# Expert results of a mixture-of-experts block added to the output rows by accumulating scatters

**Profiler page.** The page is one execution under the profiler, slowest core; times in us unless marked ns, Lnnn a source line. Parts: engine busy times, 40 slices in busy tenths (PEclk is TensorE's granted clock), DMA queues, the critical chain, the costliest instruction groups (busy, mean ns, idle before and its releaser), DMA issues.

```text
span 310.7 us, 7990 instructions
## 1 busy us (share of the span) xinstructions
PE 244.5 (79%) x1897; PEld 207.2 (67%) x1898; DVE 241.0 (78%) x994; ACT 179.6 (58%) x520; POOL 192.4 (62%) x185
## 2 busy tenths in 40 slices
PE   0999999999999999630089999999999999983000
PEld 0787878777777777520068898998989989872000
DVE  3358998888888889979529988898888888867042
ACT  3246756555565665637027778787878777873000
POOL 6203577777777777787600777777777777778500
PEclk9999999999999999955559999999999999998555
DMA  7998011111111111115341322233232322191188
GB/s 224 284 342 247 19 36 37 36 35 35 35 35 35 36 35 41 42 45 143 69 121 39 89 88 87 79 93 93 80 95 77 92 80 77 45 306 43 42 279 261
DMA packets 23702, 30.90 MB, mean 99 GB/s; under 512 B 4257, under 2 KB 16802, under 8 KB 23682
## 3 DMA queue, kind: packets, MB, share of 16 engines
q1 hardware_dynamic: 14480, 18.96, 21.1%
q0 software_dynamic: 4544, 9.48, 9.2%
q10 hardware_dynamic: 4658, 2.23, 2.4%
HBM read 17.04 MB, written 13.61 MB: 99 GB/s over the span
## 4 chain that ended last, share of the span: by engine, by line
issue 34%; POOL 20%; DVE 15%; DMA 12%; PE 12%; SPq 2%; ACT 1%; POOLq 1%; DVEq 0%; ACTq 0%
POOL ybuf L1297 13%; DMA ybuf<-ys,dest 4%; POOL rstd L1243 4%; POOL slots L1264 4%; DMA cb_sb<-cb 3%; DVE rope_a L723 2%; DVE rope_b L723 2%; DMA wf<-ybuf 2%; DMA slots<-rows,slot 2%; PE bank L468 2%; DVE st L662 1%; DVE rows L859 1%; PE bank L482 1%; PE bank L494 1%; DVE seen L828 1%
## 5 line engine op out<-in xcount | busy, mean ns | idle before, releaser
L1297 POOL DMA_INDIRECT ybuf<-ys,dest x78 | 90.1, 1155 | 50.0 <-issue 26.2
L1264 POOL DMA_INDIRECT slots<-rows,slot x64 | 67.7, 1058 | 26.7 <-issue 14.0
L1188 ACT ACTIVATE hid<-bank,b1c 128x256 f32<-128x256 f32 x156 | 61.2, 475 | 38.6 <-PE bank L617 38.2
L1020 DVE SCALAR_TENSOR_TENSOR hhl<-hid,hhl 128x1024 f16<-128x1024 f32 x39 | 47.8, 1225 | 1.3
L630 PE MATMUL bank<-hhl,whl 128*128 128x256 f16 x156 | 42.5, 273 | 2.2 <-DVE hhl L1020 1.4
L615 PE MATMUL bank<-xtT,whl 128*128 128x256 f16 x156 | 43.5, 279 | 0.0
L617 PE MATMUL bank<-xtT,whl 128*128 128x256 f16 x156 | 43.4, 278 | 0.0
L616 PE MATMUL bank<-xtT,whl 128*128 128x256 f16 x156 | 43.4, 278 | 0.0
L632 PE MATMUL bank<-hhl,whl 128*128 128x256 f16 x156 | 42.5, 273 | 0.0
L631 PE MATMUL bank<-hhl,whl 128*128 128x256 f16 x156 | 42.5, 273 | 0.0
L1018 DVE TENSOR_SCALAR hhl<-hid 128x1024 f16<-128x1024 f32 x39 | 28.0, 717 | 13.5 <-ACT hid L1188 13.1
(11 more groups left out here) (133 smaller groups left out, 586.0 us busy)
## 6 DMA issues: line engine op xcount, KB each, us to landing
xt<-slots SPq DMA_DIRECT2D x39, 133.0 KB, 2.1
wf<-w SPq DMA_DIRECT2D x1, 2048.0 KB, 9.6
wf<-ybuf SPq DMA_DIRECT2D x4, 512.0 KB, 5.7
wf<-ybuf SPq DMA_DIRECT2D x8, 256.0 KB, 5.7
out<-x_sb ACTq DMA_DIRECT2D x8, 256.0 KB, 4.7
ybuf<-ys,dest POOLq DMA_INDIRECT x78
slots<-padt SPq DMA_DIRECT2D x8, 133.0 KB, 4.3
slots<-rows,slot POOLq DMA_INDIRECT x64
```

Of the source, the lines that this page charges most:

```text
L1020: nc.vector.scalar_tensor_tensor(out=hhl[:, c % 3, 1], in0=hid[:, c % 2], scalar=HS, in1=hi, op0=ALU.mult, op1=ALU.subtract).then_inc(hlo_ ...
L1188: op = nc.scalar.activation(hid[:, c % 2, k, :], ps_h[c % 2][k], ACT.Gelu, bias=b1c[:, bass.ds(e, 1), k], scale=1.0 / (XS * WS))
L1264: nc.gpsimd.indirect_dma_start(slots, bass.IndirectOffsetOnAxis(slot[:, par, a, k:k + 1], 0), rows[:, par, a, :], None).then_inc(scat[par] ...
L1297: nc.gpsimd.indirect_dma_start(ybuf, bass.IndirectOffsetOnAxis(dest[:, c % EU, a:a + 1], 0), ys[:, c % 3, a, :], None).then_inc(st_y[c % E ...
```

**Starting point.**

| what | value |
|---|---|
| time, median of 3 runs | 311.79 us (310.79 to 312.26) |
| span of the profiled execution | 310.7 us |
| PE busy | 244.5 us (79%) |
| DVE (VectorE) busy | 241.0 us (78%) |
| POOL (GpSimd) busy | 192.4 us (62%) |
| ACT (ScalarE) busy | 179.6 us (58%) |
| indirect DMA issues on POOL in the expert loop | 78, first at 171.1 us, last at 291.9 us |
| moved over the span | HBM read 17.04 MB, written 13.61 MB |

**Computes.**

```python
x = x + attention(layernorm(x))                  # 4096 rows of 128
h_in = layernorm(x)
w, ind = jax.lax.top_k(h_in @ Wr, 2)
w = jax.nn.softmax(w, axis=-1)
for e in range(8):
    y = gelu(h_in @ W1[e] + b1[e]) @ W2[e] + b2[e]
    out = out + combine[:, e, None] * y
return x + out
```

**Change tried.** The output tensor has 3840 spare rows for padding, and each slot row carries its token's number as an integer. SyncE stores `x1_sb` to the output rows in four pieces (`X1_PIECES` = 4, 8, 12, 16 sequences) during and after the attention steps. POOL's scatter goes to the output rows and adds to what they hold. A token's two results can come from any two experts, so the first tile of each expert waits until all tiles ahead of it have landed: SyncE waits for each tile's scatters, nine tiles (`DONE_LAG`) behind its loads, and counts them in `y_added`, and POOL waits for a count that it reads from a table. `ybuf`, the loads of it, the additions and the final stores are gone, and `ys` has six buffers in place of three.

```diff
+            sp.dma_start(out[TOK:OUT_ROWS, :].rearrange("(n p) c -> p n c", p=P),
+                         padt[:, 0:1, 0, 0:C].to_broadcast([P, PADS * RA, C])).then_inc(st_spare, 16)
+            sp.sem_inc(y_added, 1)
+            for first, end in zip((0, *X1_PIECES), X1_PIECES):
+                sp.wait_ge(x1_ok, end)
+                tiles = slice(NT * first, NT * end)
+                sp.dma_start(out[P * NT * first:P * NT * end, :].rearrange("(t p) c -> p t c", p=P),
+                             x1_sb[:, tiles, :]).then_inc(st_x1, 16)
...
+            def all_added(i, c):
+                sp.wait_ge(st_y[c % EU], 16 * RA * (i + c // EU + 1))
+                sp.sem_inc(y_added, 1)
...
-            with sp.Fori(0, EXPERT_TURNS) as i:
-                for c, r in enumerate(load_registers(sp, turn_rows[:, bass.ds(i, 1), 0:EU], SLOT_ROWS - TR)):
+            with sp.Fori(1, EXPERT_TURNS) as i:
+                for c, r in enumerate(load_turn(i)):
                     load_tile(i, EU + c, r)
+                    all_added(i - 1, 2 * EU + c - DONE_LAG)
...
-            for g in range(LOWS):
-                load_results(0, slice(IN_LOW * g, IN_LOW * (g + 1)), ld_low[g])
-            for m in range(EU):
-                sp.wait_ge(st_y[m], 16 * RA * len(range(m, TILES, EU)))
-            for g in range(HIGHS):
-                load_results(1, slice(IN_HIGH * g, IN_HIGH * (g + 1)), ld_high[g])
-            sp.wait_ge(st_out, 16 * HIGHS)
```

VectorE, in the table and in each tile of the loop:

```diff
+            nc.vector.tensor_tensor(other_expert[:, 1:TABLE], ex[:, 1:TABLE], ex[:, 0:TABLE - 1],
+                                    ALU.not_equal).then_inc(tab, 1)
+            nc.vector.tensor_tensor(tiles_before[:, 1:TABLE], other_expert[:, 1:TABLE], tiles_b[0:1, 1:TABLE],
+                                    ALU.mult).then_inc(tab, 1)
+            nc.vector.tensor_scalar(added_before[:], tiles_before[:], 1.0, None, ALU.add).then_inc(tab, 1)
...
-                nc.vector.tensor_tensor(is_one[:, m], xt[:, m, :, FIRST:HIGH + 1],
-                                        tile_expert[:, bass.ds(j, 1)].unsqueeze(2).to_broadcast([P, RA, 2]),
-                                        ALU.is_equal).then_inc(is_ok, 1)
-                dve.wait_ge(is_ok, j + 1)
-                nc.vector.tensor_tensor(more[:, m, :], is_one[:, m, :, 0], xt[:, m, :, WDIFF], ALU.mult).then_inc(more_ok, 1)
-                nc.vector.scalar_tensor_tensor(out=dest[:, m, :], in0=is_one[:, m, :, 1], scalar=float(TOK),
-                                               in1=xt[:, m, :, RES], op0=ALU.mult, op1=ALU.add)
+                nc.vector.scalar_tensor_tensor(out=more[:, m, :], in0=xt[:, m, :, FIRST],
+                                               scalar=tile_expert[:, bass.ds(j, 1)], in1=xt[:, m, :, WDIFF],
+                                               op0=ALU.is_equal, op1=ALU.mult).then_inc(more_ok, 1)
+                nc.vector.tensor_copy(dest[:, m, :], xt_i[:, m, :, TOKEN])
```

ScalarE and GpSimd:

```diff
-                if not isinstance(i, int) or c >= 3:
-                    act.wait_ge(st_y[(c - 3) % EU], 16 * RA * (i + (c - 3) // EU + 1))
+                if not isinstance(i, int) or c >= EU:
+                    act.wait_ge(st_y[c % EU], 16 * RA * (i + c // EU))
                 for a in range(RA):
-                    op = nc.scalar.mul(ys[:, c % 3, a, :], ps_y[:, a, :], wgt[:, c % EU, a:a + 1])
+                    op = nc.scalar.mul(ys[:, c % EU, a, :], ps_y[:, a, :], wgt[:, c % EU, a:a + 1])
...
+            added = [pool.alloc_register(f"added{m}") for m in range(EU)]
+            def tiles_added(part, i):
+                cells, first = {"head": (head_added[:], 0),
+                                "turn": (turn_added[:, bass.ds(i, 1), 0:EU], EXPERT_HEAD - 3),
+                                "tail": (tail_added[:], EXPERT_HEAD - 3 + EXPERT_TURNS * EU)}[part]
+                for positive, count in zip(added, load_registers(pool, cells, TILES, 1)):
+                    pool.reg_alu(positive, count, 1, ALU.max)
+                return {first + n: positive for n, positive in enumerate(added)}
...
                 for a in range(RA):
                     this = held(pool, j + 1)
                     pool.wait_ge(tab, TAB_STEPS)
+                    if a == 0:
+                        pool.wait_ge(y_added, before[c])
                     pool.wait_ge(ys_ok, this)
-                    nc.gpsimd.indirect_dma_start(ybuf, bass.IndirectOffsetOnAxis(dest[:, c % EU, a:a + 1], 0),
-                                                 ys[:, c % 3, a, :], None).then_inc(st_y[c % EU], 16)
+                    nc.gpsimd.indirect_dma_start(out, bass.IndirectOffsetOnAxis(dest[:, c % EU, a:a + 1], 0),
+                                                 ys[:, c % EU, a, :], None,
+                                                 compute_op=ALU.add).then_inc(st_y[c % EU], 16)
```

More of the change, by code:

```diff
@@ L26 @@
 THETA = 10000.0
-ROW = C + 5
-RES, FIRST, HIGH, WDIFF, WSECOND = range(C, ROW)
+ROW = C + 4
+TOKEN, FIRST, WDIFF, WSECOND = range(C, ROW)
 RA = 2
@@ L39 @@
 SLOT_ROWS = E * REGION + SPARE * TR
-Y_ROWS = TOK * TOPK + PADS * TR
+OUT_ROWS = TOK + PADS * TR
 XS, WS, HS = 64.0, 64.0, 16.0
@@ L51 @@
 CF_TILE = CF_TRI + E * E
-CF_RES = CF_TILE + TABLE
-CF_N = CF_RES + NT
+CF_TOKEN = CF_TILE + TABLE
+CF_N = CF_TOKEN + NT
 CB_ID, CB_MASK, CB_BEFORE, CB_ONES, CB_ID16 = 0, P, 2 * P, 3 * P, 4 * P
@@ L73, in block_kernel @@
         slots = nc.dram_tensor("slots", (SLOT_ROWS, ROW), F32, kind="Internal").ap()
-        ybuf = nc.dram_tensor("ybuf", (Y_ROWS, C), F32, kind="Internal").ap()
-        IN_LOW, IN_HIGH = 4 * NT, 2 * NT
-        LOWS, HIGHS = B * NT // IN_LOW, B * NT // IN_HIGH
+        X1_PIECES = (4, 8, 12, B)
         x_sb = sb("x_sb", [P, B * NT, C], F32)
@@ L152, in block_kernel @@
         tile_row = sb("tile_row", [1, TABLE], I32)
-        before_last = sb("before_last", [1, TABLE], F32)
-        low_tiles = sb("low_tiles", [1, EXPERT_UNROLL], F32)
-        low_count = sb("low_count", [1, EXPERT_UNROLL], I32)
+        other_expert = sb("other_expert", [1, TABLE], F32)
+        tiles_before = sb("tiles_before", [1, TABLE], F32)
+        added_before = sb("added_before", [1, TABLE], F32)
         head_experts = sb("head_experts", [1, 8], I32)
@@ L162, in block_kernel @@
         tail_rows = sb("tail_rows", [1, 8], I32)
+        head_added = sb("head_added", [1, 8], I32)
+        turn_added = sb("turn_added", [1, EXPERT_TURNS, 8], I32)
+        tail_added = sb("tail_added", [1, 8], I32)
         xt = sb("xt", [P, 6, RA, ROW], F32)
@@ L168, in block_kernel @@
         yT = sb("yT", [P, 2, TR], F32)
-        ys = sb("ys", [P, 3, RA, C], F32)
-        is_one = sb("is_one", [P, 6, RA, 2], F32)
+        ys = sb("ys", [P, 6, RA, C], F32)
         more = sb("more", [P, 6, RA], F32)
@@ L173, in block_kernel @@
         wgt = sb("wgt", [P, 6, RA], F32)
-        yb = wf[:].rearrange("p (k t c) -> p k t c", k=TOPK, c=C)
-        osum = x_sb
         bank = [ctx.enter_context(nc.psum_tensor(f"bank{i}", [P, 512], F32)) for i in range(8)]
@@ L207, in block_kernel @@
         rows_h = rows[:].bitcast(F16)
+        rows_i = rows[:].bitcast(I32)
+        padt_i = padt[:].bitcast(I32)
         xt_h = xt[:].bitcast(F16)
+        xt_i = xt[:].bitcast(I32)
         ld_x = {q: sem(f"ld_x{q}") for q in X_PIECES}
@@ L283, in block_kernel @@
         ld_xt = [sem(f"ld_xt{i}") for i in range(6)]
-        is_ok = sem("is_ok")
         dest_ok = sem("dest_ok")
@@ L297, in block_kernel @@
         st_y = [sem(f"st_y{i}") for i in range(6)]
[L298 to L302, removed]
+        y_added = sem("y_added")
+        st_x1 = sem("st_x1")
+        st_spare = sem("st_spare")
         AU = 2
@@ L362, in block_kernel @@
         WEIGHT_STEPS = {2: range(0, 1), 3: range(1, 2), 4: range(2, 3), B: range(3, 6), B + 1: range(6, 8)}
-        TAB_STEPS = 23
+        TAB_ROWS, TAB_EXPERTS, TAB_STEPS = 16, 20, 26
+        DONE_LAG = 9
         block = ctx.enter_context(nc.Block())
@@ L397, in _ @@
                              padt[:, e].rearrange("p a w -> p (a w)")).then_inc(st_tail, 16)
-            sp.wait_ge(tab, TAB_STEPS)
+            sp.wait_ge(tab, TAB_ROWS)
             first_rows = load_registers(sp, head_rows[:, 0:EU], SLOT_ROWS - TR)
@@ L412, in load_tile, with load_turn @@
                              slots[bass.ds(r, TR), :].rearrange("(p a) w -> p (a w)", a=RA)).then_inc(ld_xt[c % EU], 16)
+            def all_added(i, c):
+                sp.wait_ge(st_y[c % EU], 16 * RA * (i + c // EU + 1))
+                sp.sem_inc(y_added, 1)
+            def load_turn(i):
+                cells = turn_rows[:, bass.ds(i, 1), 0:EU] if not isinstance(i, int) else turn_rows[:, i:i + 1, 0:EU]
+                return load_registers(sp, cells, SLOT_ROWS - TR)
             for c, r in enumerate(first_rows):
                 load_tile(0, c, r)
-            with sp.Fori(0, EXPERT_TURNS) as i:
-                for c, r in enumerate(load_registers(sp, turn_rows[:, bass.ds(i, 1), 0:EU], SLOT_ROWS - TR)):
```

(89 more changed lines are left out.)

**After the run.** Slower: a run takes 11.3% more time than it did.

The kernel after takes 347.5 us (median of 4 runs, 346.06 to 349.91) against 312.01 us before; the ratio is 1.113, 95% interval 1.107 to 1.118. It is slower by about 35 us, where 302 us (291 to 319) were forecast. The profiled execution took 347.52 us with a span of 345.6 us. Two kernels of the experiments had runs over 1.5% longer than their fastest one, and their ratios leave these runs out.

A forecast was written before the change was run, and what follows sets the result against it. The prediction took PE (TensorE) to set the expert loop's pace, about 3.05 us a tile, with POOL hardly trailing. It summed 311.8 - 16.6 (tail) - 5 (collision) + 9 (order) + 3 (register loads) = 302 us, range 291 to 319.

The forecast's parts named there:

- a tail of 16.6 us: After the expert loop: reading, adding and storing second results behind the last landing, 310.7 - 294.1 = 16.6 us, would be removed.
- a collision of 5 us: Near the loop's end, at 271.86: a landing of 6.71 us during read-back of first results; removing it saves about 5 us.
- the order of the experts: At seven changes of expert: first add waits for earlier landings, 2.3 us each, 16 us in all; 9 us reach the end.
- register loads: On POOL (GpSimd): register loads and waits, six counts a turn, cost about 3 us more.
- the strongest way to the other side: Rival: accumulating scatters 0.25 us longer on each of 78, landings of 6 us; POOL sets pace, about 325 us; slower 0.24.
- The deeper result buffers: In the expert loop: they let POOL's lag reach some 5 us before others wait.
- GpSimd would win time back: In the expert loop: POOL can win back 0.15 to 0.5 us a tile after the waits at changes of expert.
- the three terms for the loop: In the sum: collision removed -5 us, order of the experts +9 us, POOL's register loads and waits +3 us.

**Why the prediction was wrong.**

**The main cause.** An accumulating scatter holds GpSimd for 1.65 us on average where a plain one of the same 128 rows takes 1.15 us. 78 of them make 38.8 us more of GpSimd, which had hardly any room. The kernel after with the accumulating taken out, and all else of it kept, took 307.37 us against 347.5 us; the kernel before with the accumulating put in, and early zeros for it to add to, took 346.68 us (one run) against 312.32 us.

The profiled executions before and after differ by 34.9 us: 38.8 us of longer scatters, 15.5 us of waits at the changes of expert, 1.3 us of later start, less 8.0 us of other waits between scatters and 12.6 us of tail behind the last one. (These make 35.0, which is the 34.9 within rounding.)

**The step that failed.** The sum took off a tail of 16.6 us and a collision of 5 us, and added 9 us for the order of the experts and 3 us for register loads: 311.8 - 16.6 - 5 + 9 + 3 = 302 us. It has no term for a longer scatter. It took the duration of a plain scatter from the trace before for an operation that the trace before doesn't have. The prediction did name this as the strongest way to the other side, but sized it at 0.25 us a scatter with landings of 6 us. Measured were 0.50 us on average, 0.59 us between the shortest ones (1547 against 957 ns), and landings of 3.3 us. So the rival that came true did so by twice the longer issue it had assumed, and without its slow landings.

**Why it reached the end in full.** The prediction read rightly that GpSimd hardly trails TensorE: 2.9 us a tile against 3.05. At 1.65 us a scatter and 0.30 us a gap a tile takes 3.9 us, so the pace passes from TensorE to GpSimd. TensorE's busy time between 180 and 284 us fell from 100.42 to 80.92 us. The deeper result buffers don't help against a lower mean rate: SyncE waited 144.5 us for landings between the loads of tiles (103.4 us with plain scatters), and VectorE waited 56.4 us for them, as it may write new row numbers only when the scatters of the tile six before have landed.

**What the longer scatter consists of.** The software queue, which carries GpSimd's DMAs, moved the same bytes in nearly three times the packets. The kernel before, by DMA queue (packets, MB, share of 16 engines):

```profile
q0 software_dynamic: 4544, 9.48, 9.2%
```

And the kernel after:

```profile
q0 software_dynamic: 13280, 9.45, 19.9%
```

The kernel after with plain scatters:

```profile
q0 software_dynamic: 4544, 9.45, 9.1%
```

And the kernel before with accumulating scatters:

```profile
q0 software_dynamic: 13280, 9.48, 19.8%
```

So the count goes with the accumulating alone. 4544 is 142 scatters (64 of the attention steps and 78 of the loop) of 32 packets. With the 64 plain scatters at 32 each, 11232 packets are left for the 78 accumulating ones, 144 each. That each row becomes a packet of its own (128, and 16 more) would fit this, but wasn't tried with another number of rows. The Trainium skill says in "DMA: Bandwidth & Descriptors", section "SWDGE vs HWDGE vs iDMA", that GpSimd computes the descriptors of the DMAs it issues in software; that the longer time on GpSimd goes with more packets agrees with it, but no run shows that the packets are what takes the time. The Trainium skill says in "DMA: Bandwidth & Descriptors", section "Rules for kernel authors", that an accumulate reads its destination and writes it later. Here a landing took 3.3 us in the median, and 2.5 us with plain scatters to the same rows, which agrees; the read itself doesn't show in the profile's totals, as both kernels have 12.81 MB read from HBM.

**The waits at changes of expert.** The prediction gave 2.3 us to each of seven, 16 us in all. Measured were seven gaps of 2.39 to 2.92 us, 15.5 us over ordinary gaps. The mechanism was right. That the size came out is partly luck: the prediction had 3.5 to 4 us from one scatter's start to the next in place of 1.3 to 1.5, and it was 3.9 to 4.5 us in place of 1.85, so two misses cancel. It let 9 us reach the end, as GpSimd would win time back. With plain scatters that holds: with the order and without it the kernel took 307.37 and 297.93 us, 9.4 apart. With accumulating ones there is no room to win back, and taking the order out saved 16.4 us (347.5 to 331.1, or 14.2 us between the first and the last scatter of the profiled executions).

**The tail.** The prediction took off 16.6 us behind the last landing. From the end of the last scatter to the end of the program it was 17.9 us and is 5.3 us, so 12.6 us were saved: the program doesn't end with the last landing, as the next section but one shows. The collision of the last scatters with the read-back of the first results, put at 5 us, is gone as forecast. It was worth 3.7 us: with plain scatters and no order it was 11.7 us from the first scatter of tile 35 to the last one, in place of 15.4.

**GpSimd's own register loads**, put at 3 us, cost nothing that the traces show. In the kernel after, every gap between scatters is 0.30 to 0.32 us but for the seven at changes of expert, as short as the shortest before. And with plain scatters and no order, the loads still made, GpSimd went through the first 34 tiles in 105.2 us, where it had taken 105.3 us before.

**The sum without the term that it lacked.** The kernel after with plain scatters took 307.37 us where the sum says 302. Its last scatter started 5.3 us later than before (297.15 against 291.86 us), where the three terms for the loop, -5 + 9 + 3, make 7. From the end of that scatter to the end of the program it was 7.0 us, so 10.9 us of tail were saved in place of 16.6, and these 5.7 us are what the sum missed there.

**What to carry to other kernels.**

Price an operation that the trace doesn't have as unknown, above all on an engine that the new bottleneck would be: here GpSimd had 0.15 us of room in a tile and the operation took 1 us more of it. Before results are added in DRAM, count what each scatter costs the engine that issues it against the transfers and additions that it replaces; 12.6 us of tail didn't pay for 78 x 0.50 us. An order between accumulating DMAs leaves the issuing engine idle for the rest of a landing at each point where it holds, here for 2.4 to 2.9 us. With plain scatters, and so with some room to catch up, 9.4 of 13.5 us of such waits over ordinary gaps reached the end of this kernel; without room nearly all of the 15.5 us did.

**What the runs showed of the hardware that was not expected.**

An accumulating indirect DMA of 128 rows of 512 bytes took 1547 ns of GpSimd at least, a plain one 955 to 957 ns, in every kernel that had them and on two different destinations. From 330 to 346 us of the kernel after, TensorE, VectorE and ScalarE have no work, and the scatters still take 1.55 us, so the work of these engines isn't what makes them long.

The program ends with a drain of GpSimd's queue. The sequencers' instructions behind the kernel's own, in the kernel after (duration in ns, first and last start in us):

```profile
L66 POOLq DRAIN  x1: 16868/16868/16868, 328.5 to 328.5; - x1
L66 SPq DRAIN  x1: 13/13/13, 342.1 to 342.1; - x1
```

SyncE is past its last wait for a landing at 342.1 us, 3.4 us after the last scatter's start at 338.74. The drain ends at 328.5 + 16.9 = 345.4 us, and the span 0.2 us later. In the kernel with plain scatters in order:

```profile
L66 POOLq DRAIN  x1: 12458/12458/12458, 292.4 to 292.4; - x1
L66 SPq DRAIN  x1: 13/13/13, 299.5 to 299.5; - x1
```

The last scatter started at 297.15 us; the drain ends at 304.9 us, 5.4 us behind SyncE. In the kernel before it ended at 299.6 us, hidden by additions and stores until 310.7 us. So the drain ends 5.1 us after the last scatter's end with accumulating scatters and 6.8 us with plain ones, and in these kernels, whose last work is a GpSimd DMA, the program's end waits for it. Why it is longer with plain ones stays open.
